# Attention output turned by VectorE block transposes, and part of the causal mask added there

### Which function is being tuned?

```python
# x: (8, 512, 128); 16 heads of 8 columns
x = x + attn_a(layernorm(x))      # scores * decay(|q - k|), softmax over all keys, @ Wo
x = x + ffn(layernorm(x))         # shift along the sequence, relu squared, tanh gate
x = x + attn_b(layernorm(x))      # rope, one key and value head for all, causal softmax, @ wo.T
x = x + ffn(layernorm(x))

scores = einsum('bhqd,bhkd->bhqk', q, k)
scores = scores * decay           # attention A
scores = where(k > q, -inf, scores)   # attention B
out = einsum('bhqk,bhkd->bhqd', softmax(scores), v) @ wo
```

### What was edited?

It does six things.

- `copy_o`, `o_first`, `o_second` and `o_t` go. VectorE transposes the output bank in blocks of 32x32 into SBUF (`take_o`), scales by the sums (`scale_o`), and transposes in blocks of 32x32 again (`turn_o`). The heads are assigned to rows in another order for that, and the values' zero-padded layout has four variants instead of two.
- In B, the chunks of units with one key tile from the first two (`u % 3 < 2`) get no mask matmuls; VectorE adds a float32 mask to their diagonal block. The third kind of unit, with two key tiles, keeps its mask matmuls.
- The auxiliary steps stand at other units, `norms` at 5 or 6 instead of 0.
- The VectorE work of a job is cut up (sums, variance, two halves of normalising, single folds) and put at units, in B as well, where it was one list; GpSimd squares later in A.
- ScalarE copies an auxiliary step's bank after both exponentials of a unit, not between them.
- `place_v` is one copy with overlapping strides instead of two.

```diff
 def aux_steps(n):            # kind A, with the job before and the next
-        steps = [(0, "norms"), (0, "pre_xt"), (1, "q"), (2, "k")]
-            steps += [(3, "o_second"), (4, "o_t")]
+        steps = [(0, "pre_xt"), (1, "q"), (2, "k")]
+            steps += [(4, "wo")]
             steps += [(5, "q_swapped")]
-            steps += [(6, "wo")]
-        steps += [(7, "v")]
-            steps += [(10, "post_xt")]
-        steps += [(11, "o_first")]
-            steps += [(12, "ffn_k"), (13, "ffn_r"), (15, "ffn_v")]
+        steps += [(6, "norms")]
+            steps += [(8, "post_xt")]
+        steps += [(9, "v")]
+            steps += [(11, "ffn_k"), (12, "ffn_r"), (14, "ffn_v")]
...
-    steps = [(0, "norms")]
+    steps = []
         steps += [(0, "pre_xt"), (1, "q"), (2, "k")]
-    steps += [(3, "o_second"), (3, "o_t")]
+    steps += [(3, "wo")]
         steps += [(4, "q_swapped")]
-    steps += [(5, "wo")]
-        steps += [(5, "v")]
-    return steps + [(7, "post_xt"), (8, "o_first"), (9, "ffn_k"), (9, "ffn_r"), (11, "ffn_v")]
+    steps += [(5, "norms")]
+        steps += [(6, "v")]
+    return steps + [(7, "post_xt"), (9, "ffn_k"), (10, "ffn_r"), (11, "ffn_v")]
...
 # ScalarE
                     exponentials(n, u, 0)
-                    if u == 1 and n:
-                        copy_o(n - 1, 1)
-                    if u == UNITS[kind] // 2 + 1:
-                        copy_o(n, 0)
+                    exponentials(n, u, 1)
                     for at, name in aux_steps(n):
                         if at == u:
                             step(n, name)
-                    exponentials(n, u, 1)
...
 # TensorE, scores of kind B
                 for i, rows in groups:
-                    pe.matmul(... start=True, stop=False)
+                    last = pe.matmul(... start=True, stop=kt < 2)
...
-                for i, rows in groups:
-                    last = pe.matmul(slot[:, i * S:i * S + P], mask[:, 0, :], mask[:, 1, :], start=False, stop=kt < 2)
-                    if kt == 2:
+                    for i, rows in groups:
+                        pe.matmul(slot[:, i * S:i * S + P], mask[:, 0, :], mask[:, 1, :], start=False, stop=False)
                         last = pe.matmul(slot[:, i * S + 256:i * S + 384], mask[:, 0, :], mask[:, 1, :],
                                          start=False, stop=True)
...
 # VectorE
             def diagonal(n, u, pair):
-                if kind_of(n) == "B":
+                if not is_touched(n, u):
                     return
...
+                table, op = ("diag_decay", ALU.mult) if first else ("diag_causal", ALU.add)
                 dve.wait_ge(scores_done, c + 1)
-                dve.tensor_tensor(blocks, blocks, table_ap("diag_decay", 2), ALU.mult).then_inc(diag_done, 1)
+                dve.tensor_tensor(blocks, blocks, table_ap(table, 2), op).then_inc(diag_done, 1)
...
+            def take_o(n, half):
+                dve.wait_ge(products_done, unit_base(n) + UNITS[kind_of(n)] // 2 * (half + 1))
+                dve.transpose(o_blocks[:, half, :], o_bank[:]).then_inc(o_taken, 1)
+
+            def scale_o(n, half):
+                done = 2 * n + half + 1
+                dve.wait_ge(o_taken, done)
+                dve.reciprocal(inv_sum[:], flat_ap(o_blocks, half * S + sum_column(2 * half), (32, 16), (1, 2)))\
+                   .then_inc(inv_done, 1)
+                dve.wait_ge(inv_done, done)
+                src = flat_ap(o_blocks, half * (S + 2 * HD), (32, 16), (HD, 2), (1, HD))
+                dst = flat_ap(o_tok, half * 2 * HD, (32, 16), (HD, 2), (1, HD))
+                dve.tensor_tensor(dst, src, flat_ap(inv_sum, 0, (2, 16), (1, 2), (0, HD)), ALU.mult)\
+                   .then_inc(o_scaled, 1)
+
+            def turn_o(n):
+                dve.wait_ge(o_scaled, 2 * n + 2)
+                dve.transpose(o_t[:], o_tok[:].rearrange("p t d -> p (t d)")).then_inc(o_turned, 1)
...
             def job_b(n):
-                read_norms(n)
-                ...
-                gate_ffn(n)
+                for u in range(UNITS["B"]):
+                    diagonal(n, u, 0)
+                    if u == 2:
+                        scale_o(n - 1, 1)
+                        turn_o(n - 1)
+                    if u == 4:
+                        add_attention(n)
...
+                    diagonal(n, u, 1)
+                    if u == 4:
+                        post_sums(n)
+                    if u == 5:
+                        ln_variance("post", n)
+                    if u == 6:
+                        ln_normalise("post", (n - 1) % B, n)
...
```

More of the change, by code:

```diff
@@ L939, in place_v @@
                 filled(n, "v")
[L940 to L950, removed]
+                if kind_of(n + 1) == "A":
+                    src = flat_ap(aux, 0, (32, TILES * GROUPS), (HD, 4), (1, HD))
+                    dst = flat_ap(v_heads, buf * 4 * TILES * P, (32, TILES * GROUPS), (TILES * P + HD, 4), (1, HD))
+                else:
+                    src = flat_ap(aux, 0, (P, TILES), (0, 4), (1, HD))
+                    dst = flat_ap(v_shared, buf * TILES * P, (P, TILES), (32 + HD, 4), (1, HD))
@@ L951, in place_v @@
+                dve.tensor_copy(dst, src).then_inc(aux_emptied, 1)
                 dve.wait_ge(aux_emptied, copied(n, "v"))
                 dve.sem_inc(v_placed, 1)
[L954 to L965, removed]
+            def take_o(n, half):
+                dve.wait_ge(products_done, unit_base(n) + UNITS[kind_of(n)] // 2 * (half + 1))
+                dve.transpose(o_blocks[:, half, :], o_bank[:]).then_inc(o_taken, 1)
@@ new lines, in job_a @@
+                    if u == 9:
+                        take_o(n, 0)
+                    if u == 10 and post:
+                        mix(n, 0, 0)
+                        mix(n, 0, 1)
+                    if u == 11 and post:
+                        mix(n, 1, 1)
+                    if u == 12:
+                        scale_o(n, 0)
+                    if u == 13:
+                        ln_variance("pre", n + 3)
+                    if u == 14:
+                        ln_normalise("pre", (n + 2) % B, n + 3, (0, 1))
@@ new lines, in job_a @@
+                    if u == 15:
+                        ln_normalise("pre", (n + 2) % B, n + 3, (2, 3))
+            def job_b(n):
+                nxt, pre = next_kind(n), n + 2 < JOBS
+                for u in range(UNITS["B"]):
+                    diagonal(n, u, 0)
+                    if u == 2:
+                        scale_o(n - 1, 1)
+                        turn_o(n - 1)
+                    if u == 4:
+                        add_attention(n)
+                    if u == 5 and nxt:
+                        rope_sin(n)
+                    if u == 6:
+                        read_norms(n)
+                    if u == 7 and nxt:
+                        place_v(n)
+                    if u == 8:
+                        scale_o(n, 0)
+                    if u == 9:
+                        mix(n, 1, 0)
+                        mix(n, 1, 1)
+                    if u == 10:
+                        relu(n)
+                    if u == 11 and pre:
+                        ln_normalise("pre", (n + 2) % B, n + 3)
+                    diagonal(n, u, 1)
+                    if u == 1:
+                        take_o(n - 1, 1)
+                        if nxt:
+                            rope_cos(n)
+                    if u == 2 and nxt:
+                        rope_k(n)
+                    if u == 4:
+                        post_sums(n)
+                    if u == 5:
+                        ln_variance("post", n)
+                    if u == 6:
+                        ln_normalise("post", (n - 1) % B, n)
+                    if u == 7:
+                        take_o(n, 0)
+                    if u == 8:
+                        mix(n, 0, 0)
+                        mix(n, 0, 1)
+                    if u == 9 and pre:
+                        pre_sums(n)
+                    if u == 10 and pre:
+                        ln_variance("pre", n + 3)
+                    if u == 11:
+                        gate_ffn(n)
@@ L1101, in _ @@
             n = JOBS
-            normalise_o(n, 1, "o_second", n - 1)
+            take_o(n - 1, 1)
+            scale_o(n - 1, 1)
+            turn_o(n - 1)
             add_attention(n)
-            post_stats(n)
+            post_sums(n)
+            ln_variance("post", n)
             ln_normalise("post", B - 1, n)
-            mix(n, 0)
-            mix(n, 1)
+            for which in range(2):
+                mix(n, which, 0)
+                mix(n, which, 1)
             relu(n)
@@ L1187, in row_order @@
     quad = rows % 4
[L1188 removed]
+    return rows // 4 % HD, 4 * (rows // 32) + quad, quad
 def kernel(**inputs):
```

213 lines of the change are left out of this document (99 added, 114 removed).

### Where does the old version spend its time?

How to read it: one execution, slowest core, us unless ns; L and a number is a source line. 1 busy time by engine, 2 the same in 40 slices (tenths; PEclk the granted TensorE clock), 3 DMA queues, 4 the chain that set the end, 5 groups by cost and what they waited for, 6 DMA issues and landing times.

```text
span 724.2 us, 12613 instructions
## 1 busy us (share of the span) xinstructions
PE 634.8 (88%) x5093; PEld 261.6 (36%) x5093; DVE 365.7 (51%) x1078; ACT 454.6 (63%) x545; POOL 218.0 (30%) x223
## 2 busy tenths in 40 slices
PE   5688999999998999999989979989897989989894
PEld 4422323333333323323333434433343433334463
DVE  3655656665767566565736244262524425241425
ACT  1297768888788867868864545556554554656630
POOL 4240504134151503314233151422315142241011
PEclk9998979999999989989997999979999897989998
DMA  8230301203030200200001010000101000010000
GB/s 283 99 117 1 117 1 39 80 9 110 1 117 2 102 15 24 94 1 13 22 1 34 1 34 12 24 15 15 34 16 34 1 20 28 15 34 16 1 16 18
DMA packets 30269, 29.25 MB, mean 40 GB/s; under 512 B 3168, under 2 KB 28928, under 8 KB 30080
## 3 DMA queue, kind: packets, MB, share of 16 engines
q1 hardware_dynamic: 30208, 28.41, 11.8%
HBM read 4.80 MB, written 2.10 MB: 10 GB/s over the span
## 4 chain that ended last, share of the span: by engine, by line
PE 68%; DVE 19%; ACT 6%; issue 3%; POOL 3%; DMA 0%; DVEq 0%; POOLq 0%; SPq 0%
PE o_bank L801 24%; PE scores L770 6%; PE aux_bank L709 5%; ACT probs L664 5%; PE scores L777 5%; PE scores L764 4%; PE scores L761 4%; DVE post_normed L893 3%; PE aux_bank L731 2%; PE aux_bank L734 2%; DVE scores L865 2%; PE aux_bank L705 2%; DVE post_stats L870 2%; PE aux_bank L702 2%; PE scores L807 2%
## 5 line engine op out<-in xcount | busy, mean ns | idle before, releaser
L664 ACT ACTIVATE probs<-scores 128x1024 f32<-128x1024 f32 (+1 forms) x448 | 409.6, 974 | 137.4 <-DVE scores L865 71.6
L801 PE MATMUL o_bank<-probs,v_heads 128*32 128x512 f32 x1024 | 144.9, 639 | 9.3 <-ACT o_raw L639 8.8
L865 DVE TENSOR_TENSOR scores<-scores,pack_rest 128x256 f32<-128x256 f32 x256 | 105.1, 428 | 83.6 <-PE scores L764 81.9
L801 PE MATMUL o_bank<-probs,v_shared 128*32 128x512 f32 (+3 forms) x1024 | 98.3, 482 | 0.0
L764 PE MATMUL scores<-stack 32*128 32x256 f16 (+3 forms) x512 | 77.7, 306 | 4.8 <-ACT probs L664 4.8
L564 POOL TENSOR_TENSOR act_k<-relu_k 128x512 f32<-128x512 f32 x16 | 16.6, 1039 | 176.9 <-DVE relu_k L988 176.9
L770 PE MATMUL scores<-stack 32*128 32x384 f16 (+2 forms) x384 | 67.7, 350 | 0.5 <-ACT probs L664 0.5
L761 PEld LDWEIGHTS scores<-stack 32*128 32x128 f16 x384 | 18.0, 91 | 124.0 <-ACT probs L664 91.5
L777 PE MATMUL scores<-mask 128*128 128x128 bf16 x384 | 61.2, 233 | 0.0
L761 PE MATMUL scores<-stack 32*128 32x256 f16 (+2 forms) x384 | 55.1, 286 | 4.7 <-ACT probs L664 3.9
L770 PEld LDWEIGHTS scores<-stack 32*128 32x128 f16 x384 | 18.3, 92 | 89.7 <-ACT probs L664 55.5
(11 more groups left out here) (117 smaller groups left out, 826.6 us busy)
## 6 DMA issues: line engine op xcount, KB each, us to landing
stack<-parts SPq DMA_DIRECT2D x160, 128.0 KB, 2.1
out_dram<-residual SPq DMA_DIRECT2D x8, 256.0 KB, 2.3
pack_rest<-pack_rest_dram SPq DMA_DIRECT2D x1, 1742.0 KB, 7.7
pack_fold<-pack_fold_dram SPq DMA_DIRECT2D x1, 512.0 KB, 4.8
stack<-stack SPq DMA_DIRECT2D x8, 64.0 KB, 1.9
pack_first<-pack_first_dram SPq DMA_DIRECT2D x1, 272.0 KB, 2.9
residual<-x_dram SPq DMA_DIRECT2D x1, 256.0 KB, 3.2
mask<-mask_dram SPq DMA_DIRECT2D x1, 64.0 KB, 4.1
```

Of the source, the lines that this page charges most:

```text
L664: act.activation(dst, src, ACT.Exp, scale=scale / (LIFT * LIFT)).then_inc(exp_done, 1)
L801: last = pe.matmul(o_bank[32 * j:32 * j + 32, q0:S], v, probs[:, g % 4, j, col:col + S - q0], start=first, stop=final and kt == 3)
L865: dve.tensor_tensor(blocks, blocks, table_ap("diag_decay", 2), ALU.mult).then_inc(diag_done, 1)
```

### How long did it take before?

| what | value |
|---|---|
| device time, median of three | 724.24 us |
| the profiled execution's own time | 725.95 us |
| its span | 724.2 us |
| TensorE matmuls busy | 634.8 us (88%) |
| ScalarE busy | 454.6 us (63%) |
| VectorE busy | 365.7 us (51%) |
| GpSimd busy | 218.0 us (30%) |
| share of the chain that ended last | TensorE 68%, VectorE 19%, ScalarE 6%, issue 3%, GpSimd 3% |
| mean granted clock of TensorE | 0.93 of full |
| stretch 205 to 285 us (kind A), of 80 us | TensorE 74.22, VectorE 52.21, ScalarE 64.75 us |
| stretch 530 to 580 us (kind B), of 50 us | TensorE 43.34, VectorE 19.10, ScalarE 27.29 us |

### What happened to the run time?

Faster: a run takes 11.6% less time than it did.

The changed kernel takes 639.25 us (median of four runs, 638.9 to 645.91) against 724.12 us before: a ratio of 0.8838, 95% interval 0.8782 to 0.8893, or 85 us less.

What follows compares the result with a forecast made beforehand. TensorE was taken to set the pace, with VectorE in turns. Savings of 22 us in first-layer jobs, 32 us in second-layer jobs and 2 us in the tail made 56 us off 724: 668 us, range 645 to 698 us.

Steps and rivals of the forecast that it cites:

- The order: Spreading VectorE's work gives back about 1 us per first-layer job; the earlier output projection about 1.5 us per second-layer job.
- one long wait: Second-layer jobs: TensorE's wait behind 2.58 us of normalising shrinks by about 1.5 us, as the output projection comes two units earlier.
- The masks: Second-layer jobs: sixteen of 24 chunks lose two mask matmuls, 0.22 us per chunk on the chain, 3.5 us per job.
- additions and ScalarE together: Second-layer jobs: sixteen VectorE additions of 0.43 us, mostly hidden, and ScalarE's 0.97 us exponentials take back 2.5 us per job.
- the way to a slower kernel: In-order VectorE delays additions 0.5 us or more in 128 chunks, block transposes slow: 64 us cost, about 738 us; slower 0.06.
- The transposes: TensorE's transposes of the attention output go: 1.8 us per first-layer job, some 1.5 us per second-layer job.
- the tail: At the kernel's end three steps give way to one short one, 2 us saved.

Runs made afterwards that it cites:

- Two pairs put back: v back in the unit of norms and ffn_r in that of ffn_k, in second-layer jobs of the 617.4 us kernel: 638.9 us.
- the 617.4 us kernel: Changed kernel with all second-layer masks on TensorE and GpSimd's root for the normalising taken before the roped query's operations: 617.4 us, ratio 0.8532.

### Why the forecast had the sign right and the size wrong

- **Outcome and main cause.** The kernel fell from 724.1 to 639.1 us, where 668 us was forecast. Taken apart, the block transposes alone gave 35 us (689.4 us). The new order of steps and vector work on top of them gave a further 51 us (638.3 us, all masks still on TensorE). Moving the masks then gave nothing (639.1 us). The order is the main cause and the term that was mis-sized: I had put it at 20 us, 1 us per job in the first layer and 1.5 in the second. Measured, it gave nothing per job in the first layer (39.0 us with the transposes alone, 38.9 with the order and all masks on TensorE) and 6.0 us per job in the second (41.0 to 35.1), with the rest at the start and the end. The split holds in this sequence: the new order with the turn left on TensorE (and the masks on VectorE) gave no gain in three arrangements (731.6 to 741.0 us). By these runs the order pays only once the transposes are off TensorE, where the forecast added the two up.

- **What the order really removed.** The forecast looked at one long wait in each job of the second layer, ahead of the transposes of the normalised output, and put its relief down to the output projection being two units earlier. What the chain of waits showed as well, and I did not add up, were short waits of 0.78 us, wherever two auxiliary steps stood in one unit and the second waited for VectorE to empty the shared PSUM bank. Two of the steps moved by one unit in the second layer, the value projection v and the FFN's ffn_r, gave 24 us alone (689.4 to 665.8 us). Two pairs put back on a kernel whose second layer had no waits cost 2.0 us per job at full clock (32.1 to 34.1 us) and 15 to 21 us in all (617.4 to 638.9 us, on two chips). What the earlier projection gives is shown by no single run: with it put back by two units the kernel took 638.2 us against 638.3, but the vector work that moved with it no longer waited for GpSimd's reciprocal root, which the changed kernel takes late (see the masks), so that a gain hid a loss. Beside the kernel in which the root is early and the projection too, whose jobs take 32.1 us, its 34.1 us with waits of 0.78 and 1.00 us make the earlier projection worth some 2 us per job, near the 1.5 us of the forecast. One part of the order cost time: ScalarE's copies put back between a unit's two exponentials took the 617.4 us kernel to 611.8 us.

- **Clock was left out beside idle time.** My sum took a wait at its own length. Between the kernel with the transposes alone and the new order with the same matmuls, TensorE's idle time per second-layer job fell by 2.8 us and its busy time by 3.1 us as well, at a mean clock of 0.94 for 0.85. The kernel with the transposes alone had the clock at 0.50 for 10 to 14 us of each such job. It is no fixed surcharge: the two pairs put back idled 1.6 us per job and the clock stayed at 1.00. The Trainium skill's page "TensorE: Matmul & The Clock Gate", section "What's actually happening", says that activity releases a throttle which is the default; these stretches at 0.50, which began shortly behind a wait, agree with it. Dummy matmuls in the gap kept the clock up and gained nothing (690.6 us for 689.4), since they lasted longer than the wait (3.18 us for 1.6). In the first job a long piece of layer norm left a gap of 2.4 us and 6 us at 0.50 behind it; by the traces it cost 5 to 8 us.

- **The masks.** The forecast credited 3.5 us per job for the matmuls and took off 2.5 us for additions and ScalarE together, 8 us net over eight jobs. Measured: none. In this order something else held the second layer: GpSimd took a reciprocal root behind its work on the roped query, and that work stretched VectorE's small steps ahead of the root. Even with the mask left out in those units the kernel stood at 637.2 us, with 34.0 us per job at a mean clock of 0.90; with the root moved ahead of the roped query it had 30.3 us at 1.00. With that move the masks' prices came out: left out 603.0 us, mask matmuls 617.4 us, additions on VectorE 636.2 us. The matmuls cost 14 us (20 by ratio, as these ran on different chips), half or two thirds of the forecast 28; the additions cost 33 us (37 by ratio), more than they save, because VectorE's in-order list puts them behind normalising, and the normalising behind them. This is the way to a slower kernel that the forecast named, at about half the price it gave (33 of 64 us), hidden here behind the late root.

- **The transposes.** Forecast 28 us with the tail, measured 35 us. In the second layer a job fell by 1.5 us (42.5 to 41.0), as forecast; in the first by 3.1 us (42.1 to 39.0) for a forecast 1.8, with the mean clock at 1.00 for 0.95. TensorE's twelve transposes per job went, and a 128x512 block transpose out of PSUM took 0.71 us on VectorE, which no instruction of another engine was seen to wait for. The page "VectorE: DVE Perf Modes" of the Trainium skill, section "The three transpose paths", says that VectorE turns 32x32 blocks independently; the kernel's row order makes that enough.

- **The range.** It reached from 645 to 698 us because every stall term was taken small and on its own. Nothing in it allowed for a clock that follows the stalls.

- **What stays open.** Turning on TensorE inside the new order took 732.4, 741.0 and 731.6 us in three arrangements, no faster than the kernel before. It isn't settled whether three more turns of the shared bank do that or where I put the steps. Of the order's 51 us, the two steps moved apart account for 24; the earlier projection and the cut-up vector work were not taken alone, and the norms step put back on the 617.4 us kernel leaves its worth open (a ratio of 0.8573 for 0.8532, intervals that overlap). In the first layer a job takes 38.3 us in the changed kernel when the clock is full, and one of the five took 42.3 us at a mean clock of 0.88; what lowers the clock there stays open too.

### What carries over to other kernels?

Where one engine is nearly always busy, list every short wait of it in one period, by what ends it, before pricing the change: here two steps that share a buffer in one slot were a wait of 0.78 us each time, and moving one of them by a slot cost nothing elsewhere. Price work taken off the busy engine and work added to an in-order helper only after the waits are gone: here moving the masks made no difference with a late root in the way and cost 19 us (617.4 to 636.2) without it. Put a run that undoes one step beside its trace, since the undoing can take another loss away and hide the step's worth, as with the projection here. And a bundle of changes that wins should be taken apart: undoing one part of this one and moving one GpSimd instruction gave 617.4 us, and undoing a second part 611.8 us.

### What did the runs show of the hardware?

- TensorE's granted clock showed two levels, 1.00 and 0.50 of 2.4 GHz. In the changed kernel a stretch of 10 us with 6.51 us of busy time (clock 0.75 on average) was followed by 10 us at 0.50; with the gap gone, both stood at 1.00.
- The kernel with the later projection idled 1.8 us per second-layer job and kept its clock at 1.00; the one with the earlier projection idled 0.8 us and had 0.94, with the clock at 0.50 for nothing, 3 or 10 us behind one and the same wait of 0.81 us. The total of idle time doesn't tell the clock; I have no run that tells what in its distribution does.
- VectorE operations on SBUF stretched beside GpSimd's: normalising two tiles took 2.05 us while GpSimd worked and 0.59 us in the same job when it didn't. Seven small steps of the variance took 3.8 us per job beside GpSimd's work, and 1.2 us in the kernel in which that work was moved behind them. The Trainium skill's page "SBUF — State Buffer", section "Who interferes with whom", describes the port pair that the two engines share as an exclusive lock; these rows agree.
